# Eight-stage hybrid on one core: the scan stage's work re-divided, three waits and some steps of later stages moved, 32 unread products added to two stages

## What was changed

In stage 0 POOL makes g for every third unit (m % 3 == 2), from a copy of C that ACT takes out of PSUM; DVE leaves those out. ACT writes a into two PSUM banks instead of SBUF, so that the scan has one input in SBUF; C has two banks instead of four. The products are multiplied into four u buffers and four h buffers, ACT makes r of a pair ahead of the copies of the pair before, PE's C comes one unit and its y two units later than before. In stages 1 and 3 PE runs 32 fp32 products of 128x512 whose results nobody reads, behind the front's last ranks. In stages 5 and 7 place(2) stands ahead of scaled(3). In stage 6 the wait for c_setup moves behind the projections on PE and DVE. At its end ranks(0), weight(0) and route(1) come earlier, and attended(3) goes from POOL to DVE.

```diff
@@ -247,7 +247,10 @@
     m_root_ready = sem("m_root_ready")
-    m_bc_ready = sem("m_bc_ready")
+    m_b_ready = sem("m_b_ready")
+    m_c_ready = sem("m_c_ready")
+    m_c_copied = sem("m_c_copied")
+    m_gp_ready = sem("m_gp_ready")
     m_rows_ready = sem("m_rows_ready")
@@ -260,7 +263,7 @@
-    C_BANKS, Y_BANKS = (2, 3, 5, 6), (4, 7)
+    C_BANKS, A_BANKS, Y_BANKS = (2, 3), (5, 6), (4, 7)
     delta = WK[:, 0:2048].rearrange("p (c s) -> p c s", c=NB)
@@ -268,14 +271,29 @@
     m_r = WK[:, mb:mb + 2048].rearrange("p (c s) -> p c s", c=4)
-    m_a = WK[:, mb + 2048:mb + 4096].rearrange("p (c s) -> p c s", c=4)
-    m_u = WK[:, mb + 4096:mb + 5120].rearrange("p (c s) -> p c s", c=2)
+    m_u = WK[:, mb + 2048:mb + 4096].rearrange("p (c s) -> p c s", c=4)
+    m_c = WK[:, mb + 4096:mb + 5120].rearrange("p (c s) -> p c s", c=2)
     m_bx = WK[:, mb + 5120:mb + 6144].rearrange("p (c s) -> p c s", c=2)
-    m_h = WK[:, mb + 6144:mb + 7168].rearrange("p (c s) -> p c s", c=2)
+    m_h = m_z
     m_g = WK[:, mb + 7168:mb + 9216].rearrange("p (c s) -> p c s", c=4)
...
+    NU = NB * NS
...
+    def by_pool(m):
+        return m % 3 == 2
...
+    def pool_before(m):
+        return m // 3
...
+    def wait_g(eng, m):
...
+        if by_pool(m):
+            eng.wait_ge(m_gp_ready, pool_before(m) + 1)
+        else:
+            eng.wait_ge(m_g_ready, m + 1 - pool_before(m))
@@ -289,23 +307,28 @@
         pe.wait_ge(m_u_ready, 1)
-        for i in range(NB * NS + 3):
-            if i < NB * NS:
+        for i in range(NU + 5):
+            if i < NU:
                 b, n = divmod(i, NS)
...
                 nc.tensor.matmul(P[:, i % 2, :], pick_row[:, n:n + 1].broadcast_to([128, 128]), m_bc[:, b, :],
-                                 start=True, stop=True)
-                if i >= 4:
-                    pe.wait_ge(m_g_ready, i - 3)
-                nc.tensor.matmul(P[:, C_BANKS[i % 4], :], pick_row[:, NS + n:NS + n + 1].broadcast_to([128, 128]),
-                                 m_bc[:, b, :], start=True, stop=True).then_inc(m_bc_ready, 1)
-            if i >= 3:
-                b, n = divmod(i - 3, NS)
-                pe.wait_ge(m_g_ready, i - 2)
+                                 start=True, stop=True).then_inc(m_b_ready, 1)
+            if 0 <= i - 1 < NU:
+                b, n = divmod(i - 1, NS)
+                if i >= 3:
+                    if by_pool(i - 3):
+                        pe.wait_ge(m_c_copied, pool_before(i - 3) + 1)
+                    else:
+                        wait_g(pe, i - 3)
+                nc.tensor.matmul(P[:, C_BANKS[(i - 1) % 2], :], pick_row[:, NS + n:NS + n + 1].broadcast_to([128, 128]),
+                                 m_bc[:, b, :], start=True, stop=True).then_inc(m_c_ready, 1)
+            if i >= 5:
+                b, n = divmod(i - 5, NS)
+                wait_g(pe, i - 5)
                 if n == 0 and b >= 2:
                     pe.wait_ge(x_done, b)
-                nc.tensor.matmul(P[:, Y_BANKS[b % 2], :], ident[:, :], m_g[:, (i - 3) % 4, :],
+                nc.tensor.matmul(P[:, Y_BANKS[b % 2], :], ident[:, :], m_g[:, (i - 5) % 4, :],
                                  start=n == 0, stop=n == NS - 1).then_inc(m_y_ready, 1)
@@ -337,9 +360,11 @@
                 nc.scalar.activation(m_z[:, c - 1, :], m_z[:, c - 1, :], ACT.Exp, scale=0.5).then_inc(m_root_ready, 1)
-        for i in range(0, NB * NS, 2):
+        def decay(i):
             b, n = divmod(i, NS)
             for q in range(2):
+                if i >= 2:
+                    act.wait_ge(m_r_ready, i + q - 1)
                 nc.scalar.activation(m_l[:, q, :], delta[:, b, :], ACT.Ln, scale=m_half[:, n + q:n + q + 1],
@@ -348,22 +373,43 @@
+        decay(0)
+        for i in range(0, NU, 2):
+            if i + 2 < NU:
+                decay(i + 2)
             for q in range(2):
+                if i >= 2:
+                    act.wait_ge(m_h_ready, i + q - 1)
+                act.wait_ge(m_r_ready, i + q + 1)
+                nc.scalar.activation(P[:, A_BANKS[q], :], m_r[:, (i + q) % 4, :], ACT.Copy, scale=2.0, bias=-1.0)\
+                  .then_inc(m_a_ready, 1)
+            for m in (i - 1, i):
+                if m >= 0 and by_pool(m):
+                    k = pool_before(m)
+                    act.wait_ge(m_c_ready, m + 1)
+                    if k >= 2:
+                        act.wait_ge(m_gp_ready, k - 1)
+                    nc.scalar.activation(m_c[:, k % 2, :], P[:, C_BANKS[m % 2], :], ACT.Copy).then_inc(m_c_copied, 1)
...
+    def scan_pool(pool):
+        for i in range(NU + 3):
+            if i < NU:
+                pool.wait_ge(m_r_ready, i + 1)
+                if i == 0:
+                    pool.wait_ge(m_u_ready, 1)
                 if i >= 4:
-                    act.wait_ge(m_h_ready, i + q - 3)
-                act.wait_ge(m_r_ready, i + q + 1)
-                nc.scalar.activation(m_a[:, (i + q) % 4, :], m_r[:, (i + q) % 4, :], ACT.Copy, scale=2.0, bias=-1.0)\
-                  .then_inc(m_a_ready, 1)
...
-    def scan_pool(pool):
-        for i in range(NB * NS):
-            pool.wait_ge(m_r_ready, i + 1)
-            if i == 0:
-                pool.wait_ge(m_u_ready, 1)
-            if i >= 2:
-                pool.wait_ge(m_bx_ready, i - 1)
-            nc.gpsimd.tensor_tensor(m_u[:, i % 2, :], wsq[:, i // NS, :], m_r[:, i % 4, :], ALU.mult)\
-              .then_inc(m_wr_ready, 1)
+                    pool.wait_ge(m_bx_ready, i - 3)
+                nc.gpsimd.tensor_tensor(m_u[:, i % 4, :], wsq[:, i // NS, :], m_r[:, i % 4, :], ALU.mult)\
+                  .then_inc(m_wr_ready, 1)
+            m = i - 3
+            if m >= 0 and by_pool(m):
+                pool.wait_ge(m_h_ready, m + 1)
+                pool.wait_ge(m_c_copied, pool_before(m) + 1)
+                if m >= 4:
+                    pool.wait_ge(m_y_ready, m - 3)
+                nc.gpsimd.tensor_tensor(m_g[:, m % 4, :], m_h[:, m % 4, :], m_c[:, pool_before(m) % 2, :], ALU.mult)\
+                  .then_inc(m_gp_ready, 1)
@@ -399,31 +445,32 @@
         m_o = m_t[:, 0, :]
-        for i in range(NB * NS + 2):
-            if i < NB * NS:
-                dve.wait_ge(m_bc_ready, i + 1)
+        for i in range(NU + 2):
+            if i < NU:
+                dve.wait_ge(m_b_ready, i + 1)
                 dve.wait_ge(m_wr_ready, i + 1)
...
                     dve.wait_ge(m_h_ready, i - 1)
-                nc.vector.tensor_tensor(m_bx[:, i % 2, :], m_u[:, i % 2, :], P[:, i % 2, :], ALU.mult)\
+                nc.vector.tensor_tensor(m_bx[:, i % 2, :], m_u[:, i % 4, :], P[:, i % 2, :], ALU.mult)\
                   .then_inc(m_bx_ready, 1)
-            if 1 <= i <= NB * NS:
+            if 1 <= i <= NU:
                 m = i - 1
...
                 dve.wait_ge(m_a_ready, m + 1)
-                if m >= 2:
-                    dve.wait_ge(m_g_ready, m - 1)
-                nc.vector.tensor_tensor_scan(out=m_h[:, m % 2, :], data0=m_a[:, m % 4, :], data1=m_bx[:, m % 2, :],
+                if m >= 4:
+                    wait_g(dve, m - 4)
+                nc.vector.tensor_tensor_scan(out=m_h[:, m % 4, :], data0=P[:, A_BANKS[m % 2], :], data1=m_bx[:, m % 2, :],
                                              initial=0.0, op0=ALU.mult, op1=ALU.add).then_inc(m_h_ready, 1)
-            if i >= 2:
+            if i >= 2 and not by_pool(i - 2):
                 m = i - 2
                 dve.wait_ge(m_h_ready, m + 1)
+                dve.wait_ge(m_c_ready, m + 1)
                 if m >= 4:
                     dve.wait_ge(m_y_ready, m - 3)
-                nc.vector.tensor_tensor(m_g[:, m % 4, :], m_h[:, m % 2, :], P[:, C_BANKS[m % 4], :], ALU.mult)\
+                nc.vector.tensor_tensor(m_g[:, m % 4, :], m_h[:, m % 4, :], P[:, C_BANKS[m % 2], :], ALU.mult)\
                   .then_inc(m_g_ready, 1)
-            b, late = divmod(i - 4, NS)
-            if b >= 1 and late == 0 or i == NB * NS + 1:
+            b, late = divmod(i - 7, NS)
+            if b >= 1 and late == 0 or i == NU + 1:
                 b = b if late else b - 1
@@ -824,6 +871,8 @@
+    WARM = {1: 32, 3: 32}
@@ -844,6 +893,10 @@
                     ranks(step - 3)
+        if p in WARM:
+            pe.wait_ge(s_pos_ready, NB * q + 1)
+            for _ in range(WARM[p]):
+                nc.tensor.matmul(P[:, front_banks(p, 0)[1], :], center_w[:, :], sq[:, 0, :], start=True, stop=True)
         pe.wait_ge(raw_split, weights_ready(p))
@@ -1018,8 +1071,8 @@
         if p in early:
+            place(2)
             scaled(3)
-            place(2)
             route(3)
@@ -1819,7 +1872,6 @@
         norm_pe(pe, norm_of[p][0], x, p)
-        pe.wait_ge(c_setup, 2)
         pe.wait_ge(xn_ready, NB * xns[p][0] + NB)
@@ -1909,6 +1961,7 @@
         pe.wait_ge(c_parts_done, NG)
+        pe.wait_ge(c_setup, 2)
         for s in range(FIRST_UNIT, LAST_UNIT + 1):
@@ -1942,9 +1995,9 @@
             logits(1)
+            ranks(0)
             logits(2)
```

(15 more changed lines are left out.)

## Baseline

| what | value |
|---|---|
| three runs | 1632.58, 1637.27, 1638.55 us; median 1637.27 |
| the profiled execution | 1638.49 us, of which its span from the first to the last instruction is 1636.7 us |
| busy in the span | PE 1266.0 us (77%), DVE 978.3 (60%), ACT 892.5 (55%), POOL 828.6 (51%) |
| chain that ended last | PE 60%, DVE 15%, POOL 8%, issue 7%, ACT 4%, DMA 3% |
| mean granted clock of PE | 0.896 of full speed |

### Profiler output for the unedited kernel

How to read it: one execution, slowest core, us unless ns; L and a number is a source line. 1 busy time by engine, 2 the same in 40 slices (tenths; PEclk the granted TensorE clock), 3 DMA queues, 4 the chain that set the end, 5 groups by cost and what they waited for, 6 DMA issues and landing times.

```text
span 1636.7 us, 26072 instructions
## 1 busy us (share of the span) xinstructions
PE 1266.0 (77%) x8496; PEld 653.7 (40%) x8496; DVE 978.3 (60%) x1936; ACT 892.5 (55%) x1622; POOL 828.6 (51%) x731
## 2 busy tenths in 40 slices
PE   4666634977999999999870996782996888883596
PEld 1222223863223223232240884341883333331485
DVE  4999883755654655546253676544552777755353
ACT  7877542545665665656450554631772466661483
POOL 1888544641765765657516561034683033335484
PEclk8899966989999999999885997895998899995799
DMA  9999603239999000000021222001222012211223
GB/s 265 157 108 152 2 31 114 76 94 196 71 195 53 1 1 0 1 1 1 1 108 54 75 62 62 0 20 38 78 64 60 13 40 54 57 44 38 66 81 101
DMA packets 240612, 107.82 MB, mean 66 GB/s; under 512 B 108642, under 2 KB 232162, under 8 KB 239460
## 3 DMA queue, kind: packets, MB, share of 16 engines
q1 hardware_dynamic: 230500, 85.55, 35.4%
q0 software_dynamic: 9984, 20.60, 3.7%
HBM read 35.79 MB, written 68.21 MB: 64 GB/s over the span
## 4 chain that ended last, share of the span: by engine, by line
PE 60%; DVE 15%; POOL 8%; issue 7%; ACT 4%; DMA 3%; SPq 1%; DVEq 0%; POOLq 0%; ACTq 0%
PE P L480 13%; PE P L1319 8%; POOL s_slots L1102 5%; PE P L1303 5%; DVE WK L416 4%; DVE WK L2071 3%; PE P L910 3%; PE P L1278 3%; PE P L931 2%; PE P L1896 2%; PE P L909 2%; PE P L1334 2%; PE P L911 2%; PE P L1327 2%; PE P L1841 2%
## 5 line engine op out<-in xcount | busy, mean ns | idle before, releaser
L1117 POOL DMA_INDIRECT s_outs<-WK x184 | 220.3, 1197 | 143.7 <-ACT WK L1001 105.0
L1455 POOL TENSOR_TENSOR WK<-WK 128x1024 f32<-128x1024 f32 x96 | 226.4, 2358 | 58.1 <-ACT WK L1404 57.6
L1495 DVE TENSOR_REDUCE y<-P 128x2 f16<-128x1024 f32 x128 | 157.6, 1231 | 150.7 <-PE P L1278 150.7
L1102 POOL DMA_INDIRECT s_slots<-WK x128 | 126.1, 985 | 132.4 <-DVE WK L792 96.1
L480 PE MATMUL P<-WK,w_hl 128*128 128x256 f16 (+1 forms) x1380 | 174.1, 280 | 3.9 <-issue 1.3
L1404 ACT ACTIVATE WK<-P 128x512 f32<-128x512 f32 x256 | 138.9, 595 | 50.5 <-PE P L1306 50.5
L365 POOL TENSOR_TENSOR WK<-WK 128x512 f32<-128x512 f32 x64 | 129.4, 2023 | 57.4 <-ACT WK L349 41.3
L480 PEld LDWEIGHTS P<-WK,w_hl 128*128 (+1 forms) x1380 | 133.4, 105 | 30.5 <-issue 13.2
L1319 PE MATMUL P<-WK 128*64 128x512 f32 x512 | 138.1, 618 | 0.2 <-ACT WK L1404 0.2
L909 PE MATMUL P<-w_hl,WK 128*128 (+1 forms) x644 | 123.8, 221 | 10.0 <-DVE WK L1066 9.9
L2071 DVE CUSTOM_DVE_ANT_0 WK<-P,WK 128x128 bf16<-128x128 f32 (+3 forms) x256 | 110.6, 487 | 28.0 <-PE P L1858 27.9
(11 more groups left out here) (268 smaller groups left out, 2674.5 us busy)
## 6 DMA issues: line engine op xcount, KB each, us to landing
s_slots<-blank SPq DMA_DIRECT2D x4, 10270.0 KB, 73.9
WK<-s_slots SPq DMA_DIRECT2D x92, 130.0 KB
WK<-s_outs SPq DMA_DIRECT2D x32, 256.0 KB, 4.8
c_bounce<-raw SPq DMA_DIRECT2D x16, 256.0 KB, 2.0
s_outs<-WK POOLq DMA_INDIRECT x184
s_slots<-WK POOLq DMA_INDIRECT x128, 2.3
raw<-in_f_up SPq DMA_DIRECT2D x1, 2048.0 KB, 7.7
raw<-in_f_down SPq DMA_DIRECT2D x1, 2048.0 KB, 11.9
```

The source lines that it names most:

```text
L1102: nc.gpsimd.indirect_dma_start(s_slots[q], bass.IndirectOffsetOnAxis(ap=s_pos[:, t, i:i + 1], axis=0), rows_u[:, t, i, :], None).then_inc( ...
L1117: nc.gpsimd.indirect_dma_start(s_outs, bass.IndirectOffsetOnAxis(ap=blk_u[:, slot, t, TOK_SLOT:TOK_SLOT + 1], axis=0), s_o[:, ring, t, :], ...
L1455: nc.gpsimd.tensor_tensor(a_sum[:, g % 2, :, :], first, a_pt[:, m % PBUF, :, :], ALU.add)\
L1495: nc.vector.tensor_reduce(out=a_nm[:, g % 2, t, 0:65:64], in_=P[:, 0:2, :], op=ALU.max, axis=AX.X, negate=True).then_inc(a_max_done, 1)
```

## A guess before measuring

DVE was taken to bound the scan, scatters the start of the mixture blocks, with POOL and PE waits on the path. Terms 10.9 + 1.0 + 4.5 + 6.4 + 8.4 = 31.2 us off 1638.49 gave 1607 us, range 1596 to 1622.

## Timing with the edit

Change in run time: -1.3%.

The changed kernel takes 1616.24 us (median of four runs, 1609.43 to 1622.80) against 1637.4 us (1632.58 to 1638.55): a ratio of 0.987, 95% interval 0.9825 to 0.9914. The profiled execution took 1609.43 us, the fastest of the four; its span is 1607.7 us. The forecast was 1607 us, with a range of 1596 to 1622.

A forecast was written before the change was run, and what follows sets the result against it.

The forecast's parts named there:

- Bound and mechanism of the scan: Scan: DVE is full; 21 g products leave it at 0.47 us net each, POOL's product shortens; −10.9 us with the ramp.
- The scan out of PSUM at no cost: Scan: reading a from PSUM costs nothing, bounds −2 and +4 us over 64 scans.
- The products: Stages 1 and 3: 32 products end 6.2 and 4.5 us before the rows, cost nothing; clock gain −1.0 us.
- place(2): Stage 5: put ahead of scaled(3), chunk 2 scatters earlier and chunk 3 starts at 1125.3 instead of 1129.83: −4.5 us.
- c_setup: Stage 6: with the wait moved, projections start 5.6 us earlier; −6.4 us with the clock's share.
- The clock's 0.8: Stage 6: PE's shorter pause removes some half clock at the projections' start, 0 to 1.5 us, taken as 0.8.
- The end of stage 6: Into stage 7: first scatter at 1477.3 instead of 1486.25, less a 0.5 us POOL wait: −8.4 us.
- Rival 1: Scan: ACT or PE takes DVE's place, giving 0 to 5 us instead of 10.9; about 1615; chance 0.14.
- Rival 2: Moved steps of stages 5 to 7: something else is late, half of 19.3 us goes; 1617; chance 0.12.
- Rival 3: Stages 1 and 3: unread products run into the blocks, 57.6 us at the lower clock; 1654; chance 0.02.
- Rival 4: Scan: POOL stays at 2.06 us because bx and g stretch it; +28 us there, 1646; chance 0.04.
- Rival 5: Clock holds over the gap, no engine binds: scan −14, products −4, stage 6 −7; 1600; chance 0.10.

The follow-up runs named there:

- experiment 7: Changed kernel with a in two SBUF buffers instead of two PSUM banks, POOL's share kept: 1649.36 us, ratio 1.0046 against the kernel before.
- experiment 8: Changed kernel with every g on DVE, none on POOL, a still in PSUM: 1619.59 us, ratio 0.9871 against the kernel before.
- experiment 5: Changed kernel with three bx buffers instead of two: 1612.77 us, ratio 0.9828 against the kernel before.
- experiment 10: Changed kernel with third bx buffer, 39 and 37 products, and y brought up over the scan's last units: 1603.51 us, ratio 0.9789 against the kernel before.
- experiment 6: Changed kernel with 39 unread products in stage 1 and 37 in stage 3 instead of 32: 1606.61 us, ratio 0.980 against the kernel before.
- experiment 4: Kernel before with only the moved waits and steps of stages 5, 6 and 7, no new scan or products: 1623.20 us, ratio 0.9897.
- experiment 9: Changed kernel with a third bx buffer and 39 and 37 unread products together: 1607.42 us, ratio 0.9814 against the kernel before.
- experiment 11: Changed kernel with 64 unread products instead of 32 in stages 1 and 3: 1657.26 us, ratio 1.0114 against the kernel before.
- experiment 12: Kernel before with only stage 6's c_setup waits moved behind the partial products on PE and DVE: 1629.25 us, ratio 0.9955.
- the repeat: The changed kernel measured once more, unaltered: 1615.08 us, ratio 0.9852 against the kernel before.

## Review

### Why the prediction was right, and where it was not

**Bound and mechanism of the scan: right.** DVE is the bound, POOL's product falls to 1.29 us, and the gain is that of the products left out (experiments 7 and 8). **Its size was off:** 7.9 and 7.2 us in the two traces of the table, for 10.9. Two terms were mis-sized. "A net gain of 0.58 − 0.11 = 0.47 us" is 0.36: bx starts 0.13 us behind the scan's end, not 0.03, so the bubble is 0.22 us, and 21 × 0.11 = 2.3 us are missing. And the sum has no term for the tail, the work behind the last unit: I listed "C and y merely come later" at no cost, yet the last residual waits for a row of five products where it waited for a row of two, 1.2 us. With the ramp as forecast (1 us, which no run measures by itself) that leaves 10.9 − 2.3 − 1.2 = 7.4. Both terms were taken away again in experiments 5 and 10.

**The scan out of PSUM at no cost: right**, 1215 and 1210 ns. The estimate by the Trainium skill ("VectorE: DVE Perf Modes", the section on the TRN2 errata), 4.1 us more and a total of 1611, isn't borne out by the row, though its total lies nearer to the median; what is missing there lies elsewhere.

**The products: right on time and place, wrong by 1.0 us on the clock.** They ended 6.48 and 4.61 us ahead of the turns. I took the clock as fallen in stage 1 and "on the edge" in stage 3; it was down in both, in stage 3 from the turn's very start. What I named as a reason against them, the pause behind them, is just what experiment 6 takes away.

**place(2): right.** −4.6 us for 4.5, through a pause of 2.85 us ahead of chunk 3, forecast as about 2. In experiments 4 to 7 and 9 to 11 the same stretch takes 56.5 us, but the move isn't the place: its two pauses are 3.8 to 3.9 and 2.85 us there too, while POOL waits 8.9 to 9.3 us ahead of chunk 1 instead of 7.56. A stretch of 3.4 us at half clock begins 12 us behind the first scatter in these traces. **c_setup: right** on its 5.6 us, exactly. **The clock's 0.8 there: wrong.** It came out as −1.45 in one trace and as +1.42 in the other, where the clock fell 1 us ahead of the first projection. Of the twelve traces with the move four have projections of 27.73 us and seven 30.60 to 30.81, for 29.18 before, so in most of them that term is a loss. **The end of stage 6: right** on its 8.95 us. The pause of 0.5 us ahead of chunk 1 did not come; that −8.92 + 0.41 = −8.5 us meets the 8.4 so closely is luck, as the 0.41 is one scatter of 1.62 us at 1486.34 (1.09 in the kernel before).

**Missing from the sum:** the scores take 1.0 and 1.9 us longer. Their last products ran at half clock for 3.4 us (1.92 us for eight products that took 1.07). All traces with the c_setup move show it, experiment 12 too, but for experiment 7 (scores 173.25 us, projections 29.15). So it comes with the move in most executions and not by necessity. It goes with the projections: 0.8 to 1.0 us more where they take 27.73, 1.9 to 2.0 where they take 30.6 or more. Both together change by −0.4 to −0.7 us in four traces and by +3.3 to +3.6 in seven, for −0.8 forecast. That the shorter pause ahead of the projections shifts where the clock falls later is my guess, not shown.

**The total.** By the table the profiled execution gained 29.0 us of the 31.2. The repeat gained 24.7: 1.4 us lost in the projections where 1.45 had been gained, 1.9 in the scores, 19.77 instead of 18.10 us ahead of stage 1's scatter. That the profiled execution comes within 2.2 us of the sum is in part luck: its 18.10 is a gain of 1.7 us for which the sum has no term. The median lies 21 us below the kernel before, 24 in the repeat. So, as an estimate from these traces, of the 9 us between forecast and median about 3 are the scan, 1 the products, 1 to 2 the scores and, where the clock falls ahead of them, 2 the projections. The rest is not placed: the changed kernel's first four executions spread over 13 us, and in the traces stretches of half clock fall in different places. I had put that at ±3 and set the sum against one profiled execution.

**The rivals.** Rival 1 (ACT or PE in DVE's place): not so, ACT waits for DVE. Rival 2's time (1617) is the nearest to the median, and it was right in a part: the moves alone gave 16.1 us of their 19.3. The moved steps gave what they should in their own places; what went was lost to the clock in projections and scores, which that rival does not name. Rival 3: its mechanism is real at 64 products, but 32 took 29.2 us, not 57.6, as the clock rose at 225.3. Rival 4: not so, bx and g leave POOL at 1288 ns. With a in SBUF the time, 1649, comes near its 1646, but there the scan does it, and DVE is stretched as well. Rival 5's clock that holds over the gap took 39 and 37 products.

### What to carry over

When an instruction is taken out between two dependent ones on the same engine, the second must now wait for the first one's end: find that bubble from rows (here 0.22 us against an overlapped start), and give the pair one buffer more. Price a moved wait not only where it stood: in seven of twelve traces with the moved c_setup, projections and scores at half clock took back 3.3 to 3.6 us, more than half of its 5.6. Count the tail of a deepened pipeline: each unit of lag is one more instruction of the lagging engine behind the last one. Idle PE ahead of dense work is worth filling only up to its last microsecond, and from there on each further product is paid in full.

### What was new about the hardware

- A DVE scan with two SBUF inputs and a busy POOL stretch each other: 1215 to 1659 ns, and 1288 to 1811 ns, though in the kernel before, where 63 of 64 scans began with POOL idle, only POOL paid (2.06 us, and 1.22 for the scan).
- A pause of 4.6 us on PE was enough to lose full clock (stage 3, changed kernel), one of 0.4 us wasn't (stage 1, experiment 6): the first block took 4.02 and 2.14 us.
- Stretches of half clock in unchanged stages differ between traces by as much as a stage's gain: 3.2 us won in the scan were gone in stage 4 (experiment 9), which had 17.1 us at half clock instead of 6.8.
